# Splitting a pipelined transformer block's second attention into two stages, and placing its score pairs one at a time between the first attention's projections

## What was changed

The second attention is split in two stages a period apart. A new stage C (the letter of its block stands between A and B) takes the output projection of the first attention, both norms, the projection of queries, keys and values, and their transposes; stage B, now one block later, begins with the score pairs, whose transposed keys and queries were copied in the period before. E moves one block later too, so there are 36 periods. B's eight score pairs are issued one at a time between A's key and query projections. The gelu layers of the experts, before among those projections, now stand among the transposes of A's keys and queries and take their PSUM slots from the `SCORES` ring. The query projections move from `SPARE` to `WORK`, B's value products get slots of `SPARE` of their own (`outB0`, `outB1`), the last value projection moves from stage X to the A of the following period, the query-key-value projection becomes two (`qk` and `vv`), and one A pair stands between B's output projection and the gate projections. The values computed are the same. `x1` becomes two buffers, and waits follow the new order. The diff is cut to its core; left out are the change of letters in the signals and the waits that follow from it.

```diff
@@ -42,18 +42,21 @@
-WORK = ([("A", "cum"), ("A", "k00"), ("A", "k01"), ("A", "k10"), ("A", "k11"), ("B", "kpT"), ("B", "qpT")]
-        + [("A", n) for n in ("kT0", "qT0", "kT1", "qT1", "kT2", "qT2", "kT3", "qT3")]
-        + [("B", "oB0"), ("B", "oB1"), ("B", "aT"), ("E", "down0"), ("E", "down1"), ("B", "wo0"), ("B", "wo1"),
-           ("A", "g00"), ("A", "g01"), ("A", "g10"), ("A", "g11"), ("X", "xT"), ("X", "gate_logits"), ("B", "xfT"),
+WORK = ([("A", "q00"), ("A", "k00"), ("A", "cum"), ("A", "k01"), ("A", "q01"), ("A", "k10"), ("C", "qk"), ("A", "q10"),
+         ("A", "k11"), ("A", "q11")]
+        + [("A", n) for n in ("kT0", "qT0", "kT1", "qT1", "kT2", "qT2")]
+        + [("B", "oB0"), ("B", "oB1"), ("A", "kT3"), ("A", "qT3"), ("B", "aT"), ("E", "down0"), ("E", "down1"),
+           ("B", "wo0"), ("B", "wo1"),
+           ("A", "g00"), ("A", "g01"), ("A", "g10"), ("A", "g11"), ("X", "xT"), ("X", "gate_logits"), ("C", "kpT"), ("C", "qpT"),
+           ("B", "xfT"),
            ("B", "route"), ("B", "e1a"), ("B", "e1b"), ("X", "v00"), ("X", "v01")])
 
-SPARE = [("A", "q00"), ("E", "e2a"), ("B", "attn_out"), ("E", "e3a"), ("E", "e2b"), ("B", "hT"), ("B", "qkv0"), ("B", "qkv1"),
-         ("A", "q01"), ("A", "q10"), ("A", "q11"), ("E", "e0"), ("X", "v10"), ("X", "v11")]
+SPARE = [("C", "attn_out"), ("B", "outB0"), ("C", "hT"), ("B", "outB1"), ("A", "v11"), ("C", "vv"), ("X", "v10")]
 ATTENTION = [("B", f"B{p}") for p in range(PAIRS)] + [("A", f"A{p}") for p in range(PAIRS)]
-SCORES = [("E", "e3b"), ("E", "e2c")] + ATTENTION + [("A", "yTa"), ("A", "yTb")]
+SCORES = (ATTENTION[:PAIRS] + [("E", n) for n in ("e2a", "e3a", "e0", "e2b", "e3b", "e2c")] + ATTENTION[PAIRS:]
+          + [("A", "yTa"), ("A", "yTb")])
 TURNED = ["kT0", "qT0", "kT1", "qT1", "kT2", "qT2", "kT3", "qT3", "yTa", "yTb"]
-BLOCKS_AHEAD = {"X": 2, "A": 1, "B": 0, "E": -1}
+BLOCKS_AHEAD = {"X": 2, "A": 1, "C": 0, "B": -1, "E": -2}
...
-        gelu32 = [region(2)[:, 1024 + 2 * i * T:1024 + 2 * (i + 1) * T] for i in (0, 1, 0, 1)]
-        gelu32 += [tanh_a[:, i, :] for i in range(2)]
+        in_region, in_tanh = ([ap[:, 2 * i * T:2 * (i + 1) * T] for i in range(2)]
+                              for ap in (region(2)[:, 1024:2048], tanh_a[:].rearrange("p a c -> p (a c)")))
+        gelu32 = {"e2a": in_region[0], "e3a": in_region[1], "e0": in_tanh[0], "e2b": in_region[0], "e3b": in_region[1],
+                  "e2c": in_tanh[1]}
...
         kTb = sb("kTb", [P, 4, T], F16)
         rden = sb("rden", [P, TT, HB])
-        ao = sb("ao", [P, TT, HB, DB])
+        ao = h[:].rearrange("p t (h d) -> p t h d", h=HB)
...
-            run(pool, ("A", split_cum), ("E", swiglu_lo), square_k(0, 0), ("B", rstd_o), ("B", rstd_b), square_k(0, 1),
-                ("B", square_b), ("B", weight_q), square_k(1, 0), ("B", norm_b), square_k(1, 1),
+            run(pool, square_k(0, 0), ("A", split_cum), ("C", rstd_o), ("C", rstd_b), square_k(0, 1), ("E", swiglu_lo),
+                ("C", square_b), ("C", weight_q), square_k(1, 0), ("C", norm_b), square_k(1, 1),
...
             def copy_outT_b(seg, half):
+                bank, slot, _ = work_of(seg, f"outB{half}")
                 act.wait_ge(*multiplied(seg, f"B{4 * half + 3}"))
-                act.activation(outT_b[:, 2 * half:2 * half + 2, :].rearrange("p g t -> p (g t)"), out_banks[half][:],
-                               ACT.Copy).then_inc(outT_b_ready.sem, 1)
+                if "C" in seg.offset:
+                    act.wait_ge(o_gated.sem, seg.at("C", o_gated, 3))
+                act.activation(outT_b[:, 2 * half:2 * half + 2, :].rearrange("p g t -> p (g t)"), bank[:], ACT.Copy)\
+                   .then_inc(work_freed[slot], 1)
...
+            def copy_qk(seg):
+                bank, slot = filled(seg, "qk")
+                act.wait_ge(k_lo.sem, seg.of(k_lo, 0))
+                act.wait_ge(q_lo.sem, seg.of(q_lo, 0))
+                act.activation(qk[:].rearrange("p t a h d -> p (t a h d)"), bank[:], ACT.Copy).then_inc(work_freed[slot], 1)
+
+            def copy_v(seg):
+                bank, slot = filled(seg, "vv")
+                act.activation(vb[:, :, :, 0:DB], bank[:, 0:TT * D].rearrange("p (t h d) -> p t h d", t=TT, d=DB),
+                               ACT.Copy).then_inc(work_freed[slot], 1)
...
-            gelus = ("e2a", "e3a", "e2b", "e0", "e3b", "e2c")
+            gelus = ("e2a", "e3a", "e0", "e2b", "e3b", "e2c")
-            run(act, project_q("q00"), gelu_of("e2a", h2a), tanh_kg_of("k00"), tanh_kg_of("k01"), gelu_of("e3a", h3a),
-                gelu_of("e2b", h2b), ("B", copy_hT), tanh_kg_of("k10"), copy_qk(0), copy_qk(1), copy_v(0), copy_v(1),
-                project_q("q01"), tanh_kg_of("k11"), project_q("q10"), project_q("q11"), gelu_of("e0", h0),
-                gelu_of("e3b", h3b), gelu_of("e2c", h2c), ("B", fetch_exp), ("B", copy_k_pads), ("B", copy_q_pads),
-                attend_b(0, 1, 2, 3, 4, 5), turn("kT", k_turned, 0), turn("qT", q_turned, 0), attend_b(6, 7),
-                turn("kT", k_turned, 1), ("B", lambda s: copy_outT_b(s, 0)),
-                turn("qT", q_turned, 1), turn("kT", k_turned, 2), turn("qT", q_turned, 2), ("B", lambda s: copy_outT_b(s, 1)),
-                turn("kT", k_turned, 3), turn("qT", q_turned, 3), attend_a(0, 1), ("B", copy_aT), attend_a(2, 3),
-                tanh_kg_of("g00"), tanh_kg_of("g01"), ("B", keep_head),
-                attend_a(4), tanh_kg_of("g10"), tanh_kg_of("g11"), attend_a(5), ("X", copy_xT), attend_a(6),
-                ("X", gate), ("B", copy_xfT), attend_a(7), ("B", tanh_e1), ("B", route), ("B", hi_e1), ("B", keep),
-                v_unit(0), v_unit(1), v_unit(2), ("A", turned_y), v_unit(3), ("B", fetch_gelu))
+            run(act, project_q("q00"), tanh_kg_of("k00"), attend_b(0, 1), tanh_kg_of("k01"), attend_b(2), project_q("q01"), attend_b(3),
+                ("C", copy_hT), tanh_kg_of("k10"), attend_b(4), ("C", copy_qk), attend_b(5), project_q("q10"),
+                ("B", lambda s: copy_outT_b(s, 0)), attend_b(6), tanh_kg_of("k11"), attend_b(7), project_q("q11"),
+                ("A", lambda s: tanh_of_v(s, 3)), ("E", fetch_gelu), gelu_of("e2a", h2a), gelu_of("e3a", h3a),
+                ("B", lambda s: copy_outT_b(s, 1)), turn("kT", k_turned, 0), gelu_of("e0", h0), turn("qT", q_turned, 0),
+                gelu_of("e2b", h2b), ("C", copy_v), turn("kT", k_turned, 1), gelu_of("e3b", h3b), turn("qT", q_turned, 1),
+                gelu_of("e2c", h2c), ("E", fetch_exp), turn("kT", k_turned, 2), turn("qT", q_turned, 2), attend_a(0),
+                turn("kT", k_turned, 3), attend_a(1), turn("qT", q_turned, 3), ("B", copy_aT), attend_a(2, 3),
+                ("B", keep_head), attend_a(4), tanh_kg_of("g00"), tanh_kg_of("g01"),
+                attend_a(5), tanh_kg_of("g10"), tanh_kg_of("g11"), ("X", copy_xT), attend_a(6),
+                ("X", gate), ("C", copy_k_pads), ("C", copy_q_pads), ("B", copy_xfT), attend_a(7), ("B", tanh_e1), ("B", route), ("B", hi_e1), ("B", keep),
+                v_unit(0), v_unit(1), v_unit(2), ("A", turned_y))
...
             def first_norm(seg):
 
-                dve.wait_ge(x2_head.sem, seg.of(x2_head, 0))
+                x1 = x1s[seg.offset["C"] % 2]
+                dve.wait_ge(x2_head.sem, seg.at("C", x2_head, 0))
+                if "B" in seg.offset:
+                    wait_used(dve, seg, ["wo0", "wo1"])
                 for t in range(TT):
                     dve.tensor_scalar(z[:, t, :], x1[:, t, :], mv_b[:, t, 0:1], r_b[:, 0, t:t + 1],
                                       ALU.subtract, ALU.mult).then_inc(z_ready.sem, 1)
...
@@ -1397,21 +1408,20 @@
-            run(dve, ("A", take_cum), gelu_lo("e2a", h2a), silu_kg("k00"), sum_qk("q", 0, 0), ("B", stats_of_o),
-                sum_qk("k", 0, 0), ("B", layernorm_o), ("B", stats_of_b), silu_kg("k01"), ("B", layernorm_b),
-                gelu_lo("e3a", h3a), ("B", split_hT), gelu_lo("e2b", h2b), silu_kg("k10"), sum_qk("k", 0, 1), ("B", root_b),
-                sum_qk("q", 0, 1), silu_kg("k11"), ("B", pads), sum_qk("k", 1, 0), sum_qk("q", 1, 0), sum_qk("q", 1, 1),
-                sum_qk("k", 1, 1), ("A", root_qk), ("A", lambda s: scale_qk(s, 0)), turn("kT", k_turned, 0),
-                turn("qT", q_turned, 0), ("A", lambda s: scale_qk(s, 1)), turn("kT", k_turned, 1), turn("qT", q_turned, 1),
-                gelu_lo("e0", h0), turn("kT", k_turned, 2), turn("qT", q_turned, 2),
-                turn("kT", k_turned, 3), turn("qT", q_turned, 3), gelu_lo("e3b", h3b), ("B", outputs_b), gelu_lo("e2c", h2c),
-                ("E", route_weights), copy(0), ("X", stats_x), copy(1), ("E", lambda s: mix(s, (0, 1, 2, 3))),
-                ("E", stats_of_out), ("B", first_norm), copy(2), ("E", finish), ("B", residual_b), ("X", layernorm_x),
-                silu_kg("g00"), silu_kg("g01"), copy(3),
-                ("B", normalize_b), silu_kg("g10"), silu_kg("g11"), copy(4), ("X", split_xT), copy(5),
```

(129 more changed lines are left out.)

56 lines of the change are left out of this document (19 added, 37 removed).

## The program it belongs to

```python
# first attention, per block
k = short_conv(x @ Wk, kconv_w); v = short_conv(x @ Wv, vconv_w); q = x @ Wq
q = group_rmsnorm(q, qnw, H);    k = group_rmsnorm(k, knw, H)
scores = einsum('bhtd,bhsd->bhts', qh, kh) * scale + decay       # causal
out = einsum('bhts,bhsd->bhtd', softmax(scores), vh)
out = (out / rms * onw * silu(x @ Wg)) @ Wo
x = x + layernorm(out)
# second part, per block
h = rms(layernorm(x), n1_w)
q, k, v = rms(heads(wq), qn_w), rms(heads(wk), kn_w), heads(wv)  # 16 heads of 8
ao = softmax(causal(q @ k.T * HD ** -0.5)) @ v @ wo.T            # first 32 channels set to 0
x2 = layernorm(x) + ao
xf = rms(x2, n2_w)
wts = top-2 of softmax(xf @ gate_w.T), normalised
o0 = gelu(xf @ e0_up.T) @ e0_down.T
o1 = silu(xf @ e1_w1.T) * (xf @ e1_w2.T) @ e1_down.T
o2 = gelu(gelu(gelu(xf @ e2_l1.T) @ e2_l2.T) @ e2_l3.T) @ e2_l4.T
o3 = gelu(gelu(xf @ e3_down.T) @ e3_up.T) @ e3_out.T
x = x + layernorm(x2 + wts-weighted sum of o0..o3)
```

## Baseline

| | before |
|---|---|
| time, median of 3 (lowest to highest) | 3297.29 us (3288.96 to 3297.96) |
| profiled execution, its own time | 3302.2 us |
| span of that execution | 3300.4 us |
| PE (TensorE matmul) busy | 2754.4 us, 83% of the span |
| DVE busy | 2298.5 us, 70% |
| ACT busy | 1517.3 us, 46% |
| POOL busy | 1209.5 us, 37% |
| granted TensorE clock, mean over the span | 0.896 |
| one period in the middle (from the ACT step L772 at 1537.08 us to the same step of the next period at 1636.25 us) | 99.2 us |

### Its profile

How to read it: one execution, slowest core, us unless ns; L and a number is a source line. 1 busy time by engine, 2 the same in 40 slices (tenths; PEclk the granted TensorE clock), 3 DMA queues, 4 the chain that set the end, 5 groups by cost and what they waited for, 6 DMA issues and landing times. The chain is left out here.

```text
span 3300.4 us, 59809 instructions
## 1 busy us (share of the span) xinstructions
PE 2754.4 (83%) x21888; PEld 1805.8 (55%) x21888; DVE 2298.5 (70%) x5922; ACT 1517.3 (46%) x2720; POOL 1209.5 (37%) x1761
## 2 busy tenths in 40 slices
PE   0788888888888888888888888888888888888875
PEld 0455556555556555556555556555556555556553
DVE  5567776767776767767767777777767667777664
ACT  0345544455544455544445544545544445544443
POOL 2333433343333343434343434333334333434331
PEclk9889988898888889989888889989989889989887
DMA  3111101111101111101111101111101111101110
GB/s 109 45 43 42 33 19 45 42 45 45 30 19 45 43 45 45 39 9 45 43 45 45 36 13 45 43 45 45 42 9 43 43 45 45 42 10 42 42 43 4
DMA packets 125114, 128.43 MB, mean 39 GB/s; under 512 B 30484, under 2 KB 111768, under 8 KB 124568
## 3 DMA queue, kind: packets, MB, share of 16 engines
q1 hardware_dynamic: 100248, 74.22, 8.1%
q0 software_dynamic: 24576, 50.38, 5.7%
HBM read 18.85 MB, written 4.98 MB: 7 GB/s over the span
## 5 line engine op out<-in xcount | busy, mean ns | idle before, releaser
L802 ACT ACTIVATE probs<-scores 128x768 f32<-128x768 f32 x512 | 410.8, 810 | 366.8 <-PE scores L1538 236.9
L763 ACT ACTIVATE tanh_a<-work 128x512 f32<-128x512 f32 x256 | 152.9, 597 | 463.9 <-PE work L1462 462.4
L1462 PE MATMUL work<-w_k,xh 128*128 128x512 f16 x1024 | 305.5, 380 | 0.0
L1536 PE MATMUL scores<-arena 128*128 128x256 f16 (+1 forms) x1024 | 260.4, 264 | 0.0
L1099 DVE SCALAR_TENSOR_TENSOR arena<-tanh_a,work 128x512 f32<-128x512 f32 x256 | 171.9, 682 | 116.3 <-ACT tanh_a L763 115.0
L1634 PE MATMUL scores<-mask,identb 128*128 128x384 bf16 x512 | 175.1, 436 | 92.6 <-ACT kTb L860 91.9
L1537 PE MATMUL scores<-q,k 70*128 70x256 f16 (+3 forms) x1024 | 249.8, 265 | 0.0
L693 POOL DMA_DIRECT2D q<-o_sb x128 | 70.0, 547 | 428.0 <-ACT o_sb L792 428.0
L1150 DVE TENSOR_TENSOR arena<-work,arena 128x512 f16<-128x512 f32 x128 | 88.2, 689 | 197.7 <-ACT arena L786 195.6
L1552 PE MATMUL pv<-vs,probs 128*128 128x65 f32 x1024 | 220.2, 300 | 0.0
L1551 PE MATMUL pv<-vs,probs 128*128 128x65 f32 x1024 | 218.8, 299 | 1.4 <-ACT probs L802 1.4
(11 more groups left out here) (327 smaller groups left out, 7235.5 us busy)
## 6 DMA issues: line engine op xcount, KB each, us to landing
arena<-arena SPq DMA_DIRECT2D x512, 64.0 KB, 2.6
arena<-o_sb POOLq DMA_DIRECT2D x512, 64.0 KB, 2.5
k<-arena SPq DMA_DIRECT2D x256, 64.0 KB, 2.6
q<-o_sb POOLq DMA_DIRECT2D x256, 64.0 KB, 2.4
x_load<-in_L_attn_x SPq DMA_DIRECT2D x32, 128.0 KB, 2.1
x_keep<-in_L_attn_x SPq DMA_DIRECT2D x32, 128.0 KB, 2.1
out<-x_keep SPq DMA_DIRECT2D x32, 128.0 KB, 1.8
arena<-in_L_attn_kconv_w SPq DMA_DIRECT2D x1, 2048.0 KB
```

What stands on the lines that cost most here:

```text
L763: act.activation(tanh_a[:, n % 2, :], bank[:], ACT.Tanh, scale=0.5).then_inc(tanh_kg.sem, 1)
L802: act.activation(probs[kept][:], score_banks[slot][:, :, 0:3 * P], ACT.Exp).then_inc(scores_read[slot], 1)
L1462: last = pe.matmul(out_ap, lhs(a, j), rhs(b, j), start=start and n == 0, stop=stop and n == total - 1)
L1536: pe.matmul(dst, k1[:, i, p, keys], q1[:, i, p, toks], start=True, stop=False)
```

## Expected

TensorE was taken to bound the steady state. Waits and clock saved, less new waits, gave net 4 us a period, 128 us over 32 periods; a drain about 25 us longer left about 100 us less: 3195 us, range 3090 to 3310.

## Timing with the edit

The kernel now needs 6.8% more time.

The kernel became slower: 3520.19 us (3516.85 to 3524.05) against 3297.34 us for the kernel before in the same comparison, a ratio of 1.0683 (95% interval 1.0662 to 1.0703). The forecast had been 3195 us. In the page of the kernel after, TensorE is busy 70.6 us longer than before, and yet for a smaller share of the span: of the 217 us by which the profiled span grew, the other 146 are idle time of TensorE. The row PEclk is the granted clock in tenths, one digit for each of 40 slices.

A forecast was written before the change was run, and what follows sets the result against it.

The forecast's parts named there:

- TensorE sets the time of a period, and a wait also costs clock: Steady state: TensorE busy 868 of 1000 us; per 99 us period some 13 us idle, about 10 us lost to lower clock.
- Three old waits shrink, 6 us a period: TensorE waits: before first score pair 2.9 us and second attention's normed input 1.2 us vanish; before gate projections 2.4 becomes 0.5.
- New waits cost 4 us a period: Where gelus meet transposes: ScalarE's 14 us against TensorE's 11, and first transpose perhaps waiting for VectorE's scaling; 4 us for both.
- The copies of padded keys and queries moved a period ahead are free: Second attention's keys and queries copied a period ahead: 2.9 us wait before first score pair vanishes; no cost given for the copies.
- Some 2 us a period of lower clock won back: TensorE behind the three old waits: perhaps 2 us a period of lower clock saved, besides the 6 us of waits.
- The drain is longer by 25 us: End of the kernel: the extra period lengthens the drain, where TensorE is busy less than half the time, by about 25 us.
- The strongest way to the other side: ScalarE's queue of gelus and copies holds back transposes and first A pairs some 8 us a period: 3340 us; slower 0.20.

The follow-up runs named there:

- e3a: Not a run: one expert's first layer, the second gelu layer; with its low half and that of e2b earlier in VectorE's list of the kernel after, 3305.84 us.

## Looking back

### Why the kernel became slower, and where the forecast of a gain failed

The main cause is the place of two small operations in VectorE's list. The change put the experts' gelu layers among the transposes of the first attention's keys and queries, but left the low halves of two layers (what the fp16 copy of a layer's output leaves over; the next layer needs both) behind a scaling and behind further transposes. TensorE waited 178 us in all for low halves, and 17 us with these two moved forward in VectorE's list; with that, and nothing else, the kernel took 3305.84 us instead of 3520.19, against 3297 before: 214 of the 223 us lost. A second cause is about three quarters as large: with the transposes and copies of the second attention's padded keys and queries (the pads) moved from late in the period to earlier, and nothing else, it took 3365.01 us, 155 us less. The two make more than the loss; with both repaired, and the statistics of the next block put back, the changed order is faster than the old one.

Point by point:

- **TensorE sets the time of a period, and a wait also costs clock.** Right. With the same matmuls, TensorE's busy time went from 2825 us (mean granted clock 0.874) in the changed kernel to 2609 us (0.958) with the low halves, the pads and the statistics moved forward.
- **Three old waits shrink, 6 us a period.** Two did: the wait ahead of the second attention's pairs went from 92 us in all to 2, and that for the normed input, which was to vanish, from 39 to 17. The third, ahead of the gate projections, was to fall from 2.4 us a period to 0.5 by the pair put in front of them, and stayed (77.5 to 65.1 us in all). The change had also moved the next block's statistics behind the mixing of the experts; GpSimd works through its list in order and took the root of these first, so the end of the expert output came later. With the statistics alone put back it fell to 10 us, 0.3 us for each of 29 times, and the kernel took 3484.5 us, 36 us less.
- **New waits cost 4 us a period.** This is the step that failed. Expert layers alone cost 5.6 us a period (178.4 / 32), the padded keys' and queries' copies 2.4 (76.0 / 32), key projections 1.4 (45.0 / 32), the next block's transposes 1.1 more (62.0 against 27.5 us) and the first transposes, which wait for the scaling on VectorE, 0.9 more (35.4 against 6.3 us), some 11 us. Only the last of these had been foreseen as a wait of this kind. For the rest the forecast had added up ScalarE's work (14 us) and set it against TensorE's (11 us). It counted eight transposed copies ahead of the first exponential where the list has six, but the sum was about right: ScalarE was busy 13.6 us from the last tanh of the values (1643.74 us) to that exponential (1665.12 us). The sum was not what mattered: no engine was short of time there: in the 18 us (from 1645 us on) where gelus and transposes meet, TensorE was busy 11.3 us, ScalarE 10.3 and VectorE 9.7. What counted was the order in which the lists of three engines pass work to each other. The input of the low half of one expert's first layer (e3a) was ready at 1647.37 us, and the low half began at 1653.22, while VectorE sat idle for 1.0 us and then scaled for 2.35 us. The Trainium skill, page "PSUM — Partial Sum Buffer", section "Engine vs sequencer instructions", says that the queues of ScalarE, VectorE and GpSimd are strict FIFO; the trace agrees, with an operation ready for 5.85 us behind an engine that was idle for a part of it.
- **The copies of padded keys and queries moved a period ahead are free.** This was taken for granted and is wrong. They stood behind an exponential for which ScalarE waited 3.3 us, and TensorE's next transposes needed the slot that they free. With pads and copies earlier the kernel took 3365.01 us, 155 us less. The wait had been 76 us; TensorE's idle time fell by 43 us, as other waits took a part of the place, and its busy time by 117 us: the work behind that wait, 9.6 us at a granted clock of 0.52 in one period, was done in 5.6 us of busy time at 1.00.
- **Some 2 us a period of lower clock won back.** It went the other way: the mean clock fell from 0.896 to 0.874. In the period looked at, the part without these waits ran at 1.00, the two parts with them at 0.74 and 0.81, and with the low halves or the pads moved forward the mean rose to 0.911 and 0.915. Of the 217 us by which the profiled span grew, 146 are idle time of TensorE and 71 busy time; a part of the 71 is that the change issues one projection in two and so has 192 small matmuls more.
- **The drain is longer by 25 us.** Right in kind: from the last copy of a normed block to the end it is 39 us longer, and 22 us longer in the kernel with all three moves.
- **The strongest way to the other side** was named as ScalarE's queue of gelus and copies holding back the transposes, 3340 us. The place was right. The engine was not: ScalarE's list stayed as it was in the kernel of 3305.84 us. And the size, 43 us over the time before, was a fifth of the 223 us lost; the pads and a lower clock were not in it.

The moved score pairs were not at fault. Where they stand in the changed kernel, TensorE was busy 36.7 of 39.3 us at full clock. With the low halves, the pads and the statistics all moved forward the kernel took 3079.95 us, 0.9345 of the time before (0.9324 to 0.9365).

What stays open: what the 45 us of key projections waiting for VectorE cost, which no run took away; and whether the pads' transposes or their copies on ScalarE cost more, as one run moved both. Of the 440 us that the three moves give together, about half shows as idle time of TensorE (219 us less) and half as busy time (216 us less), but no run changed the waits without the clock.

### What to carry to other kernels

When work is moved into a stretch where three engines pass it round, write down for each dependent step when its input is ready and what stands before it in its engine's list; sums of busy time per engine say nothing on this. Put the short operation that the next layer needs ahead of long ones that nothing waits for yet, and look for copies that free a slot behind an operation which itself waits. Look also at the lists that the change moves only in passing: statistics moved by a few places held up a chain on another engine.

### What the runs showed of the hardware beyond what was expected

A wait on TensorE can cost more in the clock than in idle time. With the copies of the pads moved away from behind a waiting exponential, TensorE's idle time fell by 43 us and the busy time of the same 22080 matmuls by 117 us (2825.0 to 2707.9). The rows show the way. In the changed kernel TensorE worked at the full clock, waited 2.79 us, and then did two transposes, a score pair, two groups of value products, the router and two expert layers in 9.60 us at a granted clock of 0.52; without that wait the same work was at 1.00 all through and kept TensorE busy for 5.56 us. The Trainium skill, page "TensorE: Matmul & The Clock Gate", section "HAM oscillation — how this bites in real kernels", describes a kernel that pays for a lower clock behind each repeated wait; the trace agrees in kind, with these 0.52 and 1.00.

The two do not come in a fixed ratio. With the two low halves alone moved forward, idle time fell by 115 us and busy time by 100 us (2825.0 to 2724.9).
